# Nine layer norms of a transformer tower moved into the blocks of the stages that read them

### What does this kernel compute?

```python
    h = _L0_tok_ref(x, L0_tok_W, L0_tok_b)
    h = jnp.concatenate([jnp.broadcast_to(cls_tok, ...), h], axis=1)          # 32 x 65 x 256
    h = h + _L0_attn_ref(_layernorm(h, axis=-1), ...)   # 16 heads, fixed-point rounded
    h = h + _L0_ffn_ref(_layernorm(h, axis=-1), ...)    # piecewise gelu
    h = h + _L1_attn_ref(_layernorm(h, axis=-1), ...)   # norms again with gamma, beta; causal softmax
    h = h + _L1_ffn_ref(_layernorm(h, axis=-1), ...)    # 2 of 8 experts, swiglu
    h = h + _L2_attn_ref(_layernorm(h, axis=-1), ...)   # windows of 32 tokens
    h = h + _L2_ffn_ref(_layernorm(h, axis=-1), ...)    # 16 gated slots, then norm with gamma, beta
    h = h + _L3_attn_ref(_layernorm(h, axis=-1), ...)   # 16 narrow heads, causal softmax
    h = h + _L3_ffn_ref(_layernorm(h, axis=-1), ...)    # 1 of 8 experts, gelu
    return h
```

### What does the change do?

`layernorm` no longer opens a block and no longer ends in a meeting. It returns four programs, one for each engine, which the stage behind it calls at the head of its own blocks. Each norm has semaphores of its own (two sets of 14, used in turn). In a stage, TensorE waits by `norm.before` for the tiles that its next group of tokens needs, one tile after another; the other engines wait by `norm.done` for all five tiles before they begin with the stage, as their first instructions write buffers that share SBUF with the norm's. The gating matmuls of the three routing stages now go group of tokens by group of tokens, with both halves of the features inside. In `attention_narrow` two norms stand in the one block: the second starts each tile behind the addition (`added`) of the first. Loads that were issued in a norm's block are issued at the head of the stage's. Nothing else of the stages is changed, and the meetings at their ends remain.

```diff
-def layernorm(nc, k, src, dst, affine=None, loads=None, twice=False, onto=None):
+LN_SEMS = "paired summed centred squared varied rooted inverted copied spread normed multiplied shifted offset added".split()
+Norm = namedtuple("Norm", LN_SEMS)
+
+def layernorm(nc, k, src, dst, affine=None, twice=False, onto=None, behind=None):
...
+    n = k.ln_sems[k.norms % 2]
...
-        block = st.enter_context(nc.Block())
-        @block.tensor
-        def _(pe):
...
+    def tile(engine, t):
+        if affine is None:
+            engine.wait_ge(n.normed, min(t + 1, ON_POOL))
+            if t >= ON_POOL:
+                engine.wait_ge(n.multiplied, t - ON_POOL + 1)
+        else:
+            engine.wait_ge(n.shifted, KC * min(t + 1, ON_POOL))
+            if t >= ON_POOL:
+                engine.wait_ge(n.offset, KC * (t - ON_POOL + 1))
+
+    def done(engine):
+        tile(engine, NF - 1)
+
+    def tensor(pe):
...
+    def vector(dve):
+        def pair(t):
+            if behind is not None:
+                dve.wait_ge(behind, t + 1)
+            nc.vector.tensor_tensor(XA[:, t], src[:, 0, cols[t]], src[:, 1, cols[t]], ALU.add).then_inc(n.paired, 1)
...
-    nc.all_engine_barrier(sems_to_clear=k.step_sems)
+    def before(engine, columns):
+        while norm.tiles < NF and norm.tiles * FT < columns:
+            tile(engine, norm.tiles)
+            norm.tiles += 1
+
+    norm.tensor, norm.scalar, norm.gpsimd, norm.vector = tensor, scalar, gpsimd, vector
+    norm.before, norm.done = before, done
+    return norm
@@ attention_fixed_point (the other stages alike)
         @block.tensor
         def _(pe):
+            norm.tensor(pe)
             def half(n, r):
                 p, i = n // PAIRS, n % PAIRS
                 g, h = p // 2, p % 2
+                norm.before(pe, (g + 1) * GT)
...
         @block.scalar
         def _(act):
+            norm.scalar(act)
+            norm.done(act)
...
@@ experts_sorted
+            norm.tensor(pe)
             pe.wait_ge(k.gate_w, 16 * k.gate_loads)
-            for x in range(KC):
-                for q in range(4):
-                    mm = nc.tensor.matmul(k.ps[6][32 * q:32 * q + 32, 0:512], WG[:, x, :], k.XN[:, x, 512 * q:512 * q + 512],
+            for q in range(4):
+                norm.before(pe, 512 * (q + 1))
+                for x in range(KC):
+                    mm = nc.tensor.matmul(k.ps[0][32 * q:32 * q + 32, 0:512], WG[:, x, :], k.XN[:, x, 512 * q:512 * q + 512],
                                           start=(x == 0), stop=(x == KC - 1))
             mm.then_inc(k.filled, 1)
+            norm.done(pe)
@@ windows, PE
+                norm.before(pe, max((x + 1) * GT, 3 * FT + 1))
@@ tower
-        layernorm(nc, k, k.H, k.XN, loads=load_tables)
-        attention_fixed_point(nc, k)
-        layernorm(nc, k, k.H, k.XN, loads=load_attn1)
-        ffn_piecewise(nc, k, zero_stores)
...
+        attention_fixed_point(nc, k, layernorm(nc, k, k.H, k.XN), load_tables)
+        ffn_piecewise(nc, k, layernorm(nc, k, k.H, k.XN), load_attn1, zero_stores)
+        attention_softmax(nc, k, layernorm(nc, k, k.H, k.XN, k.A1LN, twice=True))
+        experts_sorted(nc, k, layernorm(nc, k, k.H, k.XN), load_late, "swiglu", 2, ...)
+        small_tables(nc, k)
+        windows(nc, k, layernorm(nc, k, k.H, k.XN), skewed)
+        windows_out(nc, k, skewed)
+        gated_slots(nc, k, layernorm(nc, k, k.H, k.XN), 16, k.WG2, k.BG2[:, :], gate2)
+        inner = layernorm(nc, k, k.XN, k.XN, k.F2LN, onto=k.H)
+        attention_narrow(nc, k, inner, layernorm(nc, k, k.H, k.XN, behind=inner.sems.added))
+        experts_sorted(nc, k, layernorm(nc, k, k.H, k.XN), no_loads, "gelu", 1, ...)
```

More of the change, by code:

```diff
@@ L13 @@
 from concourse import mybir
+from collections import namedtuple
 from contextlib import ExitStack
@@ L86, in layernorm @@
     k.norms += 1
+    n = k.ln_sems[k.norms % 2]
+    cols = [slice(t * FT, (t + 1) * FT) for t in range(NF)]
+    norm = Ctx()
+    norm.sems, norm.tiles = n, 0
     with ExitStack() as st:
@@ L96, in layernorm @@
         ROOT = sb("ln_root", [128, 1])
-        block = st.enter_context(nc.Block())
[L98 to L103, removed]
-        @block.tensor
-        def _(pe):
-            def mean(t):
-                pe.wait_ge(k.paired, t + 1)
-                if t >= 2:
[L110 to L141, removed]
-                for c in range(KC):
[L143 to L213, removed]
@@ L214, in layernorm, with mean @@
-    nc.all_engine_barrier(sems_to_clear=k.step_sems)
+    def tile(engine, t):
[10 more added lines that the diff above has]
+    def tensor(pe):
+        def mean(t):
+            pe.wait_ge(n.paired, t + 1)
+            if t >= 2:
+                pe.wait_ge(n.centred, t - 1)
+            nc.tensor.matmul(sums[t % 2][:, 0:FT], k.MEAN[:, :], XA[:, t], start=True, stop=True).then_inc(n.summed, 1)
+        mean(0)
+        for t in range(NF + 1):
+            if t + 1 < NF:
+                mean(t + 1)
+            if t < NF:
+                pe.wait_ge(n.squared, t + 1)
+                if t >= 2:
+                    pe.wait_ge(n.rooted, t - 1)
+                for c in range(KC):
+                    for b in range(4):
+                        mm = nc.tensor.matmul(variance[t % 2][32 * b:32 * b + 32, 0:Q], k.MEAN[:, 0:32],
+                                              SQ[:, t % 2, c, b * Q:(b + 1) * Q], start=(c == 0), stop=(c == KC - 1))
+                mm.then_inc(n.varied, 1)
+            if t >= 1:
+                u = t - 1
+                pe.wait_ge(n.inverted, u + 1)
+                if u >= 2:
+                    pe.wait_ge(n.copied, u - 1)
+                for i in range(2):
+                    for a in range(2):
+                        rows = slice(64 * a, 64 * a + 64)
+                        mm = nc.tensor.matmul(spread(u)[:, a, i * Q:(i + 1) * Q], k.PICK[rows, i, :], RS[rows, u % 2, :],
+                                              start=True, stop=True)
+                mm.then_inc(n.spread, 1)
@@ new lines, in scalar, with shift @@
+    def scalar(act):
+        def shift(t):
+            act.wait_ge(n.normed, t + 1)
+            for c in range(KC):
+                nc.scalar.activation(dst[:, c, cols[t]], dst[:, c, cols[t]], ACT.Identity, scale=affine[:, c:c + 1],
+                                     bias=affine[:, KC + c:KC + c + 1]).then_inc(n.shifted, 1)
+        nc.scalar.activation(ROOT[:, :], k.EPS[:, 0:1], ACT.Sqrt)
+        for t in range(NF + 2):
+            if 1 <= t <= NF:
+                u = t - 1
+                act.wait_ge(n.varied, u + 1)
+                if u >= 2:
+                    act.wait_ge(n.inverted, u - 1)
+                nc.scalar.activation(SD[:, u % 2], variance[u % 2][:, 0:Q], ACT.Sqrt, scale=scale, bias=eps).then_inc(n.rooted, 1)
+            if t < NF:
+                act.wait_ge(n.centred, t + 1)
+                if t >= 2:
+                    act.wait_ge(n.varied, t - 1)
+                nc.scalar.activation(SQ[:, t % 2], XC[:, t], ACT.Square).then_inc(n.squared, 1)
+            if 2 <= t < ON_POOL + 2:
+                u = t - 2
+                act.wait_ge(n.spread, u + 1)
+                if u >= 2:
+                    act.wait_ge(n.normed, u - 1)
+                nc.scalar.activation(RB[:, u % 2].rearrange("p (a q) -> p a q", a=2), spread(u), ACT.Copy).then_inc(n.copied, 1)
+            if affine is not None and t >= 4:
+                shift(t - 4)
@@ new lines, in gpsimd @@
+    def gpsimd(pool):
+        for t in range(ON_POOL):
+            pool.wait_ge(n.copied, t + 1)
+            nc.gpsimd.tensor_tensor(dst[:, :, cols[t]], XC[:, t],
+                                    RB[:, t % 2].unsqueeze(1).to_broadcast([128, KC, FT]),
+                                    ALU.mult).then_inc(n.normed, 1)
+    def vector(dve):
[3 more added lines that the diff above has]
+            nc.vector.tensor_tensor(XA[:, t], src[:, 0, cols[t]], src[:, 1, cols[t]], ALU.add).then_inc(n.paired, 1)
+        pair(0)
+        pair(1)
+        for t in range(NF + 1):
+            if t + 2 < NF:
+                pair(t + 2)
+            if t < NF:
+                dve.wait_ge(n.summed, t + 1)
+                nc.vector.tensor_tensor(XC[:, t], src[:, :, cols[t]],
+                                        sums[t % 2][:, 0:FT].unsqueeze(1).to_broadcast([128, KC, FT]),
+                                        ALU.subtract).then_inc(n.centred, 1)
+            if t >= 1:
+                u = t - 1
+                dve.wait_ge(n.rooted, u + 1)
+                if u >= 2:
+                    dve.wait_ge(n.spread, u - 1)
+                nc.vector.reciprocal(RS[:, u % 2], SD[:, u % 2]).then_inc(n.inverted, 1)
+        for t in range(ON_POOL, NF):
+            dve.wait_ge(n.spread, t + 1)
+            nc.vector.tensor_tensor(halves(dst[:, :, cols[t]]), halves(XC[:, t]),
+                                    spread(t).unsqueeze(1).to_broadcast([128, KC, 2, 2 * Q]),
```

(100 more changed lines are left out.)

### Where does the old version spend its time?

How to read it: one execution, slowest core, us unless ns; L and a number is a source line. 1 busy time by engine, 2 the same in 40 slices (tenths; PEclk the granted TensorE clock), 3 DMA queues, 4 the chain that set the end, 5 groups by cost and what they waited for, 6 DMA issues and landing times. The chain is left out here.

```text
span 2486.5 us, 47887 instructions
## 1 busy us (share of the span) xinstructions
PE 2141.6 (86%) x18803; PEld 1604.8 (65%) x18803; DVE 1639.2 (66%) x3113; ACT 1246.9 (50%) x2358; POOL 683.6 (27%) x532
## 2 busy tenths in 40 slices
PE   8899999789699999958999677777599997899857
PEld 6777777544388888748889355555376543577545
DVE  1788778479766665752222479999767865799732
ACT  2677777444355554522222377888534412355433
POOL 0677867300000000003332101010100000588534
PEclk9999999799899999978999699898789999899878
DMA  6000000082000000046888200000121000000057
GB/s 226 1 2 2 2 2 2 1 230 68 1 1 1 1 2 1 2 152 228 298 305 285 74 1 10 18 10 18 44 68 49 2 4 1 1 2 2 1 200 259
DMA packets 58634, 160.14 MB, mean 64 GB/s; under 512 B 9275, under 2 KB 37181, under 8 KB 52781
## 3 DMA queue, kind: packets, MB, share of 16 engines
q1 hardware_dynamic: 52268, 140.30, 17.4%
q0 software_dynamic: 6144, 16.79, 1.9%
HBM read 124.98 MB, written 32.08 MB: 63 GB/s over the span
## 5 line engine op out<-in xcount | busy, mean ns | idle before, releaser
L172 POOL TENSOR_TENSOR normed_x<-ln_centred,ln_rstd 128x832 f32<-128x832 f32 x27 | 52.7, 1961 | 1018.2 <-ACT ln_rstd L164 960.2
L318 PE MATMUL banks<-normed_x,weights_a 128*128 128x260 f32 x768 | 208.9, 398 | 4.1 <-PEq L214 4.1
L1937 ACT ACTIVATE w_inner<-w_inner 128x1040 f32<-128x1040 f32 (+31 forms) x256 | 207.2, 867 | 8.3 <-DVE w_inner L2015 4.6
L403 PE MATMUL banks<-normed_x,weights_a 128*128 128x260 f32 x768 | 198.8, 397 | 2.3 <-PEq L214 2.3
L1828 PE MATMUL banks<-w_inner,attn_logit_weights 128*32 128x260 f32 (+25 forms) x2048 | 128.6, 382 | 60.3 <-ACT w_inner L1937 60.3
L2010 DVE SCALAR_TENSOR_TENSOR w_inner<-w_as,pos_term,w_bs 128x520 f32<-128x520 f32 (+31 forms) x256 | 158.0, 625 | 32.6 <-ACT w_bs L1907 20.6
L1625 DVE TENSOR_TENSOR tile_buffers<-tile_act,banks 128x128 f32<-128x128 f32 x160 | 46.1, 288 | 188.3 <-ACT tile_act L1471 188.3
L403 PEld LDWEIGHTS banks<-normed_x,weights_a 128*128 128x128 f32 x768 | 137.4, 191 | 22.6 <-issue 2.5
L1828 PEld LDWEIGHTS banks<-w_inner,attn_logit_weights 128*32 128x32 f32 x2048 | 92.6, 123 | 88.3 <-ACT w_inner L1937 77.0
L318 PEld LDWEIGHTS banks<-normed_x,weights_a 128*128 128x128 f32 x768 | 133.2, 192 | 20.9 <-issue 4.3
L1399 PE MATMUL banks<-tile_buffers,weights_b 128*128 128x128 f32 x992 | 133.7, 283 | 11.3 <-DMA weights_b<-in_experts 9.1
(11 more groups left out here) (369 smaller groups left out, 5388.0 us busy)
## 6 DMA issues: line engine op xcount, KB each, us to landing
weights_b<-in_experts SPq DMA_DIRECT2D x27, 1536.0 KB, 7.9
weights_more<-in_experts SPq DMA_DIRECT2D x13, 1536.0 KB, 7.7
skewed_weights<-weights_b SPq DMA_DIRECT2D x8, 1576.2 KB
weights_b<-in_experts SPq DMA_DIRECT2D x16, 641.0 KB, 5.8
wo_weights<-skewed_weights SPq DMA_DIRECT2D x32, 264.1 KB
patches<-in_patches SPq DMA_DIRECT2D x8, 768.0 KB, 9.3
weights_a<-in_attn_wqkv SPq DMA_DIRECT2D x2, 3072.0 KB, 12.5
moe_shared<-expert_rows SPq DMA_DIRECT2D x12, 512.0 KB, 6.3
```

The source lines that it names most:

```text
L172: nc.gpsimd.tensor_tensor(dst[:, :, cols[t]], XC[:, t], RB[:, t % 2].unsqueeze(1).to_broadcast([128, KC, FT]), ALU.mult).then_inc(k.normed, 1)
L318: mm = nc.tensor.matmul(bank[:, 0:GT], k.WQKV[:, c, at:at + 128], k.XN[:, c, g * GT:(g + 1) * GT], start=(c == 0), stop=(c == KC - 1))
L403: mm = nc.tensor.matmul(lin[n % 2][:, r, 0:GT], k.WQKV[:, c, at:at + 128], k.XN[:, c, g * GT:(g + 1) * GT], start=(c == 0), stop=(c == KC ...
L1937: nc.scalar.activation(inner, inner, ACT.Gelu).then_inc(k.gelu0, 1)
```

### How fast was the old version?

| | |
|---|---|
| time, median of 3 runs | 2487.66 us (2487.63 to 2492.79) |
| time of the profiled execution | 2488.33 us, span 2486.5 us |
| TensorE (PE) busy | 2141.6 us, 86% of the span |
| VectorE (DVE) busy | 1639.2 us, 66% |
| ScalarE (ACT) busy | 1246.9 us, 50% |
| GpSimd (POOL) busy | 683.6 us, 27% |
| mean granted TensorE clock | 0.918 of full speed |
| the norm's product on GpSimd, L172 | 27 times, 1961 ns each |

### What happened to the run time?

Run time went down by 0.9%.

The changed kernel took 2469.82 us (median of 5 runs, 2465.44 to 2511.27) beside 2487.66 us before; the ratio is 0.991, 95% interval 0.9883 to 0.9937. Run again on another occasion, beside 2488.66 us for the kernel before, it took 2462.79 us, ratio 0.9902 (0.9869 to 0.9935). So it is 0.6 to 1.3% faster.

The account below looks back on a forecast made before the run. Nothing was taken as throughput-bound where the change acts: a norm is a chain between engines, ending in a meeting. Gains of 15.9, 2.8 and 1.2 us sum to 19.9, less a small loss: 2468.5 us, range 2460 to 2479.

Parts of the forecast that it names:

- A wait of 2.25 us at each of seven stages, 15.9 us: Between norm and stage: removing TensorE's wait of 2.25 to 2.3 us at seven stages gives 15.9 us.
- That the head start would reach the end of the stage: In the stages: TensorE's first matmuls start up to 2.25 us sooner, so most of that lead reaches the stage's end.
- The softmax attention, 2.8 us: Ahead of softmax attention: TensorE waited 4.1 us, but the last tiles pass gamma and beta first; estimated gain 2.8 us.
- The meeting between two norms, 1.2 us: Between the two norms that follow each other: removing their meeting gives 1.2 us.
- It adds only waits on semaphores.: Cost side of the whole change: nothing added but waits on semaphores; the meetings ahead of the norms stay.
- The granted clock as the way to the other side: Whole kernel: if denser work lowered TensorE's clock 1%, its time grows about 21 us, ending unchanged at 2489 us.
- the sum: Whole kernel: 15.9 us, 2.8 us and 1.2 us make 19.9 us, nearly all kept: 2468.5 us.
- gating groups that need tile 3 or 4: In routing stages: these groups, with the window stage, lose a small part of the 19.9 us; 0.7 us allowed.

### Why was the prediction right, and where it missed?

Forecast were 2468.5 us, from 2487.66; measured were 2469.82 us, and 2462.79 us on another occasion. The main cause of the gain is that TensorE no longer stands idle between a norm and its stage. It did so for 2.24 us or more eight times, and now its first matmul of the stage follows at once. With the norms' blocks and meetings put back into the changed kernel, the whole gain was gone (2495.87 us, ratio to before 1.0039, 1.0015 to 1.0063). It has two parts, the meeting itself and the start tile by tile. With the meetings gone but TensorE made to wait for all five tiles, the kernel took 2482.71 us (ratio to before 0.9981, 0.9961 to 1.0001; on a second occasion 0.9967), and with the start tile by tile 2462.79 us on the same chip. By the medians that is 6 us below before against 25.9. With the difference that goes with TensorE's mean granted clock taken off (1.82 us for each 0.001, from runs of one kernel at different clocks; "at equal clock" below means this) it is 5.5 against 14.1, each uncertain by 2 to 3 us. So by the medians the start tile by tile is much the larger part; at equal clock it is 8.6 us beside 5.5, and the noise could make that difference.

**A wait of 2.25 us at each of seven stages, 15.9 us.** Right for the start of TensorE. Before, its first matmul stood 1.18 us behind VectorE's last product and 2.25 us behind its own last matmul of the norm; after, it stands some 1.1 us ahead of that product. With all tiles waited for it stands 0.14 us behind it, so the meeting is worth 1.04 us a stage and the head start 1.28, at the softmax attention 2.7. That makes 11.6 us of head starts by the trace; 8.6 us were measured at equal clock, and 19.9 us by the medians.

**That the head start would reach the end of the stage.** Borne out in sum and not stage by stage. The other engines wait for all tiles, but what they wait for next is TensorE's first result. In the first attention ScalarE's first instruction came 20.85 us from the norm's start before and 17.37 after, and the stage was 3.2 and 3.4 us shorter in the two traces of the changed kernel; the piecewise feed-forward was 3.9 us shorter in both. That is more than the lead of 2.3 us; behind these two norms TensorE also no longer ran at half clock, where before it did so for 4.4 and 3.4 us. The windows stage with its norm became 0.9 and 6.2 us shorter, and the last one 0.1 and 2.3 us longer.

**The softmax attention, 2.8 us.** The stage with its norm became 2.7 and 3.4 us shorter in the two traces: right in size. That the lead was carried through is not what the runs show here. TensorE's lead was 3.7 us (from 1.18 us behind VectorE's last write of the norm to 2.5 us ahead of it), because its first group needs only tile 0. But with all tiles waited for, and spare matmuls of a constant in the wait, the stage was as short (414.99 us, beside 414.96 and 414.33 with the lead), and with that wait empty it was not (418.40 and 418.28 us). So in these single traces most of this stage's gain goes with TensorE's full clock at its head, and not with its earlier start.

**The meeting between two norms, 1.2 us.** Right: where the norm ran at the same speed as before, 18.30 us in both, the stretch from one norm to the next fell from 24.16 to 22.89 us, 1.27 us. In the other trace the norm itself took 1.2 us longer at a lower clock, and the stretch kept its length.

**"It adds only waits on semaphores."** Wrong. The 28 semaphores that were added lengthen every clearing from 500 to 652 ns, in each of the 11 meetings that are left: 1.7 us given back. With the norms' meetings put back into the changed kernel, 20 clearings, it was 3.2 us slower than before at equal clock (within 2.3 us), where 20 x 0.152 gives 3.0.

**The granted clock as the way to the other side.** Its sign was wrong. I reckoned with denser work lowering the clock, which would have eaten the whole gain. No kernel showed that: the changed kernel had the highest mean clock, 0.9225 (0.9192 on the first occasion), the kernel before 0.9161, and the two with more meeting time 0.9131 and 0.9113. Behind the first norm, from 66 to 74 us, the clock was 0.57 before, where TensorE idled for 2.25 us, and its matmuls followed each other every 0.43 us until 72.8 us; it was 1.00 after, with one matmul every 0.22 us. 0.5 is the lower level, 1.2 GHz, and 1.00 the upper, 2.4 GHz. By the Trainium skill, page "TensorE: Matmul & The Clock Gate", section "Part 1: The HAM clock gate (the 'warmup' mystery)", a gate lets the array run at half rate unless it has been busy of late; this place of the trace agrees. The wait was not the whole of it: the clock had fallen at 65.98 us, in the norm's last small matmuls, 1.4 us before the wait began.

**Why the sum still came out.** In part by luck. In the first pair of traces the half clock came to the same total, 407 and 408 us, though it lay elsewhere: in the 8 us behind the norms of the eight stages it went from 36.9 to 17.3 us, and in the norms themselves from 47.6 to 70.6. The trace's own terms give seven leads of 2.3 us and one of 3.7 for the softmax, 19.9 us, and 1.2 for the two norms, less 1.7 for the clearing: 19.4 us, where the spans differ by 18.4. The last stage gave back 1.8 us, as its norm ran longer at half clock (11.3 us against 3.8) and took 18.2 us instead of 16.4; that was so in both traces. The prediction allowed 0.7 us for gating groups that need tile 3 or 4; no run measures that term by itself. On the other occasion the same two kernels were 25.9 us apart by the medians and 14.1 us at equal clock.

**What stays open.** On the second occasion the changed kernel was 25.9 us faster than the one before, of which 11 to 12 us go with its higher mean clock. Whether this clock is owed to TensorE not idling behind the norms is not settled. With all tiles waited for and spare matmuls put into the wait, the clock behind the first norm rose from 0.79 to 1.00, and at the softmax attention the stage became 3.3 to 3.4 us shorter with no earlier start. But the mean over the kernel stayed (0.9168 beside 0.9162) and so did the ratio to before (0.9964 beside 0.9967). That does not refute it either, as at the seven other stages the spare matmuls ran past the wait and put off the start, by 9.9 us in all. A filling that fits the wait was not run. Between the measured 8.6 us at equal clock and the 19.9 us by the medians, I can't say how much of the head start's worth would hold on every occasion.

### What carries over to other kernels?

A meeting of all engines between a producer and the stage that reads it costs more than its own time: add the time for which the first engine of the next stage had already stood ready, as its input was there tile by tile. Read it as the idle time ahead of that engine's first instruction, and not as the gap behind the last product. It was 2.25 us here, and 1.18 us by the gap. Semaphores that are cleared at every meeting cost at every meeting, so few sets used in turn are better than many. And when two kernels differ by half a per cent, look at the mean granted clock of the runs beside the times before a mechanism is credited with all of it. Last, where an experiment fills a wait, read from its trace how long the filling took and when the next stage began before its time is believed.

### What did the runs show of the hardware?

A bare meeting of all engines took 0.9 to 1.0 us, with the change of block 1.18 us. Half of the bare one is one instruction of GpSimd, the clearing of the semaphores: 500 ns for 86 and 652 ns for 114, that is 5.7 to 5.8 ns each.

The mean granted clock of the runs of one and the same kernel went from 0.905 to 0.921, and each 0.001 was worth 1.82 us of 2490.

Behind the first norm the granted clock over 8 us was 0.57 with an idle stretch of TensorE of 2.25 us, 0.79 with one of 1.2 us, and 1.00 with none or with spare matmuls in it. Summed over the eight stages, the 8 us behind each norm held 37 us at half clock in the kernel before, 42 and 39 with the wait of 1.2 us, 17 and 12 in the changed kernel and 7 with the spare matmuls; the mean over the kernel did not rise with the last.

Eight matmul calls of 128x128 by 128 columns in float32 stand as sixteen matmuls in the trace, 2.05 us together at the full clock.
